# Six fp32 chunks and a stacked fp32r pass in the first layer of a CIN kernel, and another ScalarE order

**Profile.** The page is one execution under the profiler, slowest core; times in us unless marked ns, Lnnn a source line. Parts: engine busy times, 40 slices in busy tenths (PEclk is TensorE's granted clock), DMA queues, the critical chain, the costliest instruction groups (busy, mean ns, idle before and its releaser), DMA issues.

```text
span 1242.6 us, 12955 instructions
## 1 busy us (share of the span) xinstructions
PE 1182.7 (95%) x4208; PEld 789.5 (64%) x4208; DVE 1108.5 (89%) x744; ACT 793.6 (64%) x892; POOL 1041.5 (84%) x483
## 2 busy tenths in 40 slices
PE   0489999999999999999999999999999999999998
PEld 0156666666666666666666666666666666676665
DVE  1279999999999898999999998899999988999895
ACT  1157766766677666576667657667667666757663
POOL 6669999999999888898999988888999988756662
PEclk9789999999999999999999999999999999999999
DMA  7788776787777767667767865767777777675420
GB/s 217 165 188 181 169 174 161 163 183 170 165 153 157 180 139 166 147 148 161 172 163 162 182 152 134 164 154 160 180 168 159 157 156 159 154 155 129 106 51 1
DMA packets 125849, 192.75 MB, mean 155 GB/s; under 512 B 75026, under 2 KB 80470, under 8 KB 113494
## 3 DMA queue, kind: packets, MB, share of 16 engines
q1 hardware_dynamic: 109166, 177.15, 63.0%
q10 hardware_dynamic: 6376, 12.14, 3.8%
q0 software_dynamic: 10240, 2.64, 1.9%
HBM read 179.55 MB, written 12.32 MB: 154 GB/s over the span
## 4 chain that ended last, share of the span: by engine, by line
PE 88%; DMA 3%; DVE 3%; POOL 3%; issue 2%; ACT 1%; SPq 0%; DVEq 0%; ACTq 0%; POOLq 0%
PE z L393 31%; PE z L405 11%; PE z L420 11%; PE z L407 11%; PE z L429 7%; PE z L440 7%; PE z L431 7%; POOL lo L350 2%; DVE prod L634 1%; POOL gathered L339 1%; DMA x_spread<-x_dram 1%; PE z L456 1%; PE z L467 1%; DVE half_prod L643 1%; DMA x_dram<-x 1%
## 5 line engine op out<-in xcount | busy, mean ns | idle before, releaser
L350 POOL TENSOR_TENSOR lo<-prod,hi 128x2048 fp32r<-128x2048 f32 x159 | 735.1, 4624 | 101.7 <-ACT hi L794 62.7
L634 DVE TENSOR_TENSOR prod<-x_slice,x_spread 128x2048 f32<-128x2048 f32 x224 | 511.5, 2284 | 67.1 <-ACT x_slice L784 56.2
L393 PE MATMUL z<-prod,w_sb 128*128 128x512 f32 (+1 forms) x960 | 437.4, 597 | 43.7 <-DVE prod L634 43.7
L794 ACT CAST hi<-prod 128x2048 fp32r<-128x2048 f32 x160 | 305.1, 1907 | 125.1 <-DVE prod L634 124.2
L339 POOL DMA_INDIRECT gathered<-table,idx x320 | 306.1, 957 | 80.8 <-issue 68.1
L393 PEld LDWEIGHTS z<-prod,w_sb 128*128 128x128 f32 (+1 forms) x960 | 183.4, 191 | 228.0 <-issue 216.8
L405 PE MATMUL z<-hi,w_lo 128*128 128x512 f32 x640 | 255.8, 400 | 11.8 <-ACT hi L794 11.8
L407 PE MATMUL z<-hi,w_hi 128*128 128x512 f32 x640 | 253.7, 396 | 0.0
L651 DVE TENSOR_TENSOR half_lo<-half_prod,half_hi 128x1024 fp32r<-128x1024 f32 x192 | 233.6, 1217 | 13.7 <-ACT half_hi L802 11.3
L802 ACT CAST half_hi<-half_prod 128x1024 fp32r<-128x1024 f32 x192 | 194.6, 1014 | 79.7 <-DVE half_prod L643 73.4
L643 DVE TENSOR_TENSOR half_prod<-x_slice,x_spread 128x1024 f32<-128x1024 f32 x192 | 235.4, 1226 | 1.3
(11 more groups left out here) (41 smaller groups left out, 346.1 us busy)
## 6 DMA issues: line engine op xcount, KB each, us to landing
x_spread<-x_dram SPq DMA_DIRECT2D x64, 1024.0 KB, 7.3
x_spread<-x_dram SPq DMA_DIRECT2D x160, 256.0 KB, 4.7
x_rot<-x_dram SPq DMA_DIRECT2D x32, 768.0 KB
x_rot<-x_dram SPq DMA_DIRECT2D x32, 576.0 KB
x_dram<-x ACTq DMA_DIRECT2D x64, 128.0 KB, 4.0
x_left<-x_dram SPq DMA_DIRECT2D x32, 192.0 KB
x_rot<-x_dram SPq DMA_DIRECT2D x32, 192.0 KB
gathered<-table,idx POOLq DMA_INDIRECT x320
```

The source lines that it names most:

```text
L350: nc.gpsimd.tensor_tensor(lo[:, slot], prod[:, PROD_SLOT[at]], hi[:, slot], ALU.subtract).then_inc(lo_made[layer, g], 1)
L393: mm = nc.tensor.matmul(z[layer][:], w, prod[0:rows, slot, k, :], start=(start and k == 0), stop=(stop and c == chunks[-1]))
L634: nc.vector.tensor_tensor(prod[0:ROWS0 if layer == 0 else P, slot, 0:len(chunks), :], left, right, ALU.mult).then_inc(made[layer, g], 1)
L794: nc.scalar.copy(hi[:, slot], prod[:, PROD_SLOT[at]]).then_inc(hi_made[layer, g], 1)
```

**Timings so far.**

| | before |
|---|---|
| median of three runs (range) | 1245.32 us (1244.91 to 1246.36) |
| profiled execution: time, span | 1244.46 us, 1242.6 us |
| busy PE, DVE, ACT, POOL | 1182.7 (95%), 1108.5 (89%), 793.6 (64%), 1041.5 (84%) us |
| DMA moved, mean | 192.75 MB, 155 GB/s |
| chain that ended last | PE 88%, DMA 3%, DVE 3%, POOL 3%, issue 2% |
| DVE product of three layer-1 chunks (120x1536), mean from 300 to 882 us | 1749 ns |
| DVE product of two chunks (128x1024), the same stretch | 1226 ns |
| DVE sum over 128x512, the same stretch | 677 ns |

**Task.**

```python
e = jnp.stack([tbl_f[ids[:, f]] for f in range(39)], axis=1)     # 1024 x 39 x 16
x0 = xk = e
for idx, (W, b) in enumerate(params):                            # 3 layers of 128
    z = relu(jnp.einsum('bhd,bkd,hks->bsd', x0, xk, W) + b[None, :, None])
    if idx != 2:
        xk = z[:, :64, :]
        direct.append(z[:, 64:, :])
    else:
        direct.append(z)
h = jnp.concatenate([jnp.sum(jnp.concatenate(direct, 1), -1), dense_ctx], axis=1)
y = relu(relu(h @ W_top1 + b_top1) @ W_top2 + b_top2) @ W_top3
```

**Modification.** Layer 1's 780 pairs of 39 fields are laid out anew: 128 rows (39 fields times 3, and 11 more) times 6 chunks in fp32, and the last 40 pairs in one extra pass "X". Its 120 rows hold the 40 pairs three times: with the low part of the product against the high weights, the high part against the high weights, and the high part against the low weights, so that one fp32r product covers them. X uses the `half_prod` buffer and the `half_hi` slots, whose order is now worked out over all users. On ScalarE, slices move ahead of the evacuations, and the relus of the top layers stand last in a step; `direct` has two buffers instead of three.

```diff
+REP0, CH0 = 3, 6
+MAIN_ROWS = REP0 * FIELDS
+MORE_ROWS, MORE_DELTA = 11, 17
+ROWS0 = MAIN_ROWS + MORE_ROWS
+X_LEFT, X_RIGHT, X_A, X_B = 11, 29, 4, 10
+X_ROWS = X_A * X_B
+X_ALL = 3 * X_ROWS
...
@@ sync: save_x0 makes 3 transfers (was 2), rotate_x0 9 (was 6) and these:
+                if t > 0:
+                    sp.wait_ge(half_made[0, X], t)
+                for q in range(3):
+                    rows = slice(q * X_ROWS, (q + 1) * X_ROWS)
+                    src = bass.AP(x0_dram, (t * SAVED_ROWS + X_LEFT) * COLS, [[COLS, X_B], [0, X_A], [1, COLS]])
+                    sp.dma_start(x_left[rows, :], src).then_inc(x_left_landed, 16)
+                    src = bass.AP(x0_dram, (t * SAVED_ROWS + X_RIGHT) * COLS, [[COLS, X_B], [COLS, X_A], [1, COLS]])
+                    sp.dma_start(x_right[rows, :], src).then_inc(x_right_landed, 16)
...
@@ tensor
+            def x_pass(s, stop=False):
+                if there(s, 0):
+                    at = (s, 0, X, 0)
+                    pe.wait_ge(half_lo_made[0, X], count_half(at))
+                    nc.tensor.matmul(z[0][:], wx[:], half_hi[0:X_ALL, HALF_SLOT[at], 0, :], start=False,
+                                     stop=stop).then_inc(half_low_used[0, X], 1)
...
             pe.wait_ge(w0_summed, 1)
+            pe.wait_ge(wx_done, 1)
...
-                whole(s, 0, 1, stop=True)
+                whole(s, 0, 1)
+                x_pass(s, stop=True)
...
@@ vector
+            def x_product(s):
...
+                    nc.vector.tensor_tensor(half_prod[0:X_ALL, 0, :], x0_slice[0:X_ALL, SLICE_BANK[at[:3]], :], x_right[:],
+                                            ALU.mult).then_inc(half_made[0, X], 1)
+            def x_lo_part(s):
...
+                    rows = half_hi[0:X_ROWS, HALF_SLOT[at], 0, :]
+                    dve.wait_ge(half_hi_made[0, X], count_half(at))
+                    nc.vector.tensor_tensor(rows, half_prod[0:X_ROWS, 0, :], rows,
+                                            ALU.subtract).then_inc(half_lo_made[0, X], 1)
...
+            nc.vector.tensor_tensor(wxa_sb, wxa_sb, wxb_sb, ALU.add).then_inc(wx_summed, 1)
+            dve.wait_ge(wx_high, 1)
+            nc.vector.tensor_tensor(wx[64:X_ALL, :], wxa_sb[64:X_ALL, :], wx[64:X_ALL, :],
+                                    ALU.subtract).then_inc(wx_low, 1)
...
                 half_lo_part(s - 1, 2, 2, 1)
+                x_product(s)
                 product(s, 0, 1)
+                x_lo_part(s)
...
-                sum_direct2(s - 3)
                 half_product(s, 1, 4, 1)
...
                 half_lo_part(s, 2, 2, 0)
+                sum_direct2(s - 3)
...
@@ scalar, in each step
                 half_hi_part(s - 1, 2, 2, 1)
+                take_slice(s, 0, X)
+                hi_part(s, 1, 0)
+                x_hi_part(s)
                 take_slice(s, 1, 1)
-                hi_part(s, 1, 0)
                 take_slice(s, 1, 2)
                 take_slice(s, 1, 3)
                 half_hi_part(s, 1, 1, 0)
                 hi_part(s, 1, 2)
                 take_slice(s, 2, 0)
+                take_slice(s, 1, 4)
+                half_hi_part(s, 1, 1, 1)
+                take_slice(s, 2, 1)
                 leave(s - 1, 2)
-                half_hi_part(s, 1, 1, 1)
-                take_slice(s, 1, 4)
+                hi_part(s, 2, 0)
                 leave(s, 0)
-                hi_part(s, 2, 0)
-                take_slice(s, 2, 1)
+                take_slice(s, 2, 3)
                 half_hi_part(s, 1, 4, 0)
-                take_slice(s, 2, 3)
                 hi_part(s, 2, 1)
                 take_slice(s, 2, 2)
                 half_hi_part(s, 1, 4, 1)
+                take_slice(s, 2, 4)
+                half_hi_part(s, 2, 2, 0)
+                take_slice(s + 1, 0, 0)
+                take_slice(s + 1, 1, 0)
+                hi_part(s, 2, 4)
+                leave(s, 1)
                 if piece == 0:
                     relu_top1(b, 0)
...
-                take_slice(s, 2, 4)
-                take_slice(s + 1, 0, 0)
-                half_hi_part(s, 2, 2, 0)
-                hi_part(s, 2, 4)
-                take_slice(s + 1, 1, 0)
-                leave(s, 1)
```

More of the change, by code:

```diff
@@ L29 @@
 FETCH_SLOTS = 4
[L34 to L39, removed]
+REP0, CH0 = 3, 6
+MAIN_ROWS = REP0 * FIELDS
+MORE_ROWS, MORE_DELTA = 11, 17
+ROWS0 = MAIN_ROWS + MORE_ROWS
+SAVED_ROWS = 59
+ROW_PARTS = ((0, 0, 32, REP0), (96, 32, FIELDS - 32, REP0))
+X_LEFT, X_RIGHT, X_A, X_B = 11, 29, 4, 10
+X_ROWS = X_A * X_B
+X_ALL = 3 * X_ROWS
 R, C = 8, 16
@@ L56 @@
 BY_VECTOR = [(layer, g) for layer, g in GROUP_LIST if KIND[layer][g] == "V"]
+X = 2
+IN_HALVES = BY_VECTOR + [(0, X)]
 RING = 4
@@ L103, with halves_in_turn @@
                  ((0, 2, 0), (0, 2, 1), (0, 2, 3), (0, 2, 2), (0, 2, 4), (0, 2, 2)))
+def halves_in_turn():
+    slot, before, held, order = {}, {}, {}, []
+    for s in range(TILES + 2):
+        seen = {}
+        for back, layer, g in PRODUCTS if s < TILES else PRODUCTS_LAST[s - TILES]:
+            if there(s - back, layer) and (layer, g) in IN_HALVES:
+                half = seen.get((back, layer, g), back)
+                seen[back, layer, g] = half + 1
+                at = (s - back, layer, g, half)
+                slot[at] = len(order) % HALVES
+                before[at] = order[-1] if order else None
+                held[at] = order[-HALVES] if len(order) >= HALVES else None
+                order.append(at)
+    return slot, before, held
+HALF_SLOT, HALF_BEFORE, HALF_HELD = halves_in_turn()
 def left_factors():
-    uses = [(s - back, layer, g if layer else 0) for s in range(TILES + 2)
+    uses = [(s - back, layer, g if layer or g == X else 0) for s in range(TILES + 2)
             for back, layer, g in (PRODUCTS if s < TILES else PRODUCTS_LAST[s - TILES]) if there(s - back, layer)]
@@ L132, in count, with count_half, build @@
     return at[0] - at[1] + 1
-def count_half(at, half):
-    return HALVES * (at[0] - at[1]) + half + 1
-def build(nc, table, ids, bases, w0a, w0b, w1, w2, w1s, w2s, biases, dense_t, wt1, wt1d, wt2, wt3, out):
+def count_half(at):
+    s, layer, g, half = at
+    return (s - layer) * (1 if g == X and layer == 0 else HALVES) + half + 1
+def build(nc, table, ids, bases, w0a, w0b, wxa, wxb, w1, w2, w1s, w2s, biases, dense_t, wt1, wt1d, wt2, wt3, out):
     ctx = ExitStack()
@@ L152, in build @@
         w0_sb = sb("w0_sb", [ROWS0, CH0, SIZE])
+        wx = sb("wx", [X_ALL, SIZE], F32R)
         w_sb = [None] + [sb(f"w{layer}_sb", [P, NI * NJ - n_split[layer], SIZE]) for layer in (1, 2)]
@@ L167, in build @@
         x0_rot = sb("x0_rot", [ROWS0, CH0, COLS])
+        x_left = sb("x_left", [X_ALL, COLS])
+        x_right = sb("x_right", [X_ALL, COLS])
         x0_spread = sb("x0_spread", [P, 2, NI, COLS])
@@ L183, in build @@
             "p (c n) -> p c n", n=SIZE)
-        direct = sb("direct", [P, 3, COLS])
+        wxa_sb = x2_spread[0:X_ALL, NJ - 1, 0:SIZE]
+        wxb_sb = x2_spread[0:X_ALL, NJ - 1, SIZE:2 * SIZE]
+        direct = sb("direct", [P, 2, COLS])
         direct2 = sb("direct2", [P, 2, COLS])
@@ L201, in build @@
         w0_summed = sem("w0_summed")
+        wx_summed = sem("wx_summed")
+        wx_high = sem("wx_high")
+        wx_low = sem("wx_low")
+        wx_done = sem("wx_done")
         stage_landed = sem("stage_landed")
@@ L211, in build @@
         left_landed = sem("left_landed")
+        x_left_landed = sem("x_left_landed")
+        x_right_landed = sem("x_right_landed")
         rot_landed = [sem(f"rot{g}_landed") for g in range(GROUPS[0])]
@@ L223, in build @@
         high_used = {at: sem(f"high_used{at[0]}{at[1]}") for at in BY_POOL}
[L224 to L228, removed]
+        half_made = {at: sem(f"half_made{at[0]}{at[1]}") for at in IN_HALVES}
+        half_hi_made = {at: sem(f"half_hi_made{at[0]}{at[1]}") for at in IN_HALVES}
+        half_lo_made = {at: sem(f"half_lo_made{at[0]}{at[1]}") for at in IN_HALVES}
+        half_high_used = {at: sem(f"half_high_used{at[0]}{at[1]}") for at in IN_HALVES}
+        half_low_used = {at: sem(f"half_low_used{at[0]}{at[1]}") for at in IN_HALVES}
         x1_ready = sem("x1_ready")
@@ L256, in save_x0 @@
                 sp.wait_ge(rows_gathered[slot], 16 * FETCHES * (t // FETCH_SLOTS + 1))
[L257 to L260, removed]
+                for row, p, k, n in ((0, 0, 0, FETCHES), (FIELDS + QUAD, 0, 1, 4), (FIELDS + 1, BT, 0, 1)):
+                    dst = bass.AP(x0_dram, (t * SAVED_ROWS + row) * COLS,
+                                  [[DIM, P - p], [QUAD * COLS, n], [1, DIM]])
+                    sp.dma_start(dst, gathered[p:P, slot, k:k + n, :]).then_inc(x0_saved[t % 2], 16)
             def rotate_x0(t):
-                sp.wait_ge(x0_saved[t % 2], 32 * (t // 2 + 1))
+                sp.wait_ge(x0_saved[t % 2], 48 * (t // 2 + 1))
                 for g in range(GROUPS[0]):
@@ L267, in rotate_x0 @@
                     c0, n = chunks_of(0, g)[0], len(chunks_of(0, g))
```

(134 more changed lines are left out.)

7 lines of the change are left out of this document (3 added, 4 removed).

**Predicted.** The prediction took TensorE to bound the loop, with GpSimd and VectorE just inside. It summed 1245.3 - 20 (TensorE) + 4 (GpSimd in early steps) + 4 (start) + 1 (scattered waits) to about 1234 us, range 1224 to 1248.

**Effect.** The edit saved 0.54% of the run time.

The kernel takes 1240.97 us (median of 12 runs, 1236.67 to 1244.48) against 1247.21 us (12 runs) for the kernel before, measured beside it: a ratio of 0.9946, 95% interval 0.9936 to 0.9956, about 6 us faster. The profiled executions took 1241.51 and 1244.46 us and differ less, by 2.9 us of span; the kernel before happened to be profiled in an execution faster than all of these 12.

The account below looks back on a forecast made before the run.

Parts of the forecast that it names:

- the exchange on TensorE: Each step on TensorE: one fp32 product (0.86 us) replaced by one fp32r product (0.23), so a step loses 0.63 us.
- the start: Before the first and second tile: more transfers and the longer weight preparation, estimated to cost 4 us more.
- The 20 us that were put to TensorE: Whole loop: 0.63 us less in each of 32 steps, 20 us, if TensorE stays the limit.
- 4 us for that: First steps, without a top piece: GpSimd at 35.1 us lets only about 0.2 of 0.63 us through; some 4 us lost.
- VectorE near 34.4 us: VectorE in each step: near 34.4 us, just inside TensorE's limit, if the ScalarE order no longer makes it wait.
- What it added for the pass: VectorE in each step: loses a product of 1.75 us, gains one of 1.23 and two operations of about 0.65 each.
- The side on which it could have ended otherwise: VectorE keeps about 2 us of waits per step, 36.4 us in twenty steps; kernel near 1262 us; slower by over 0.2%: 0.15.

**Why the prediction was right, and which of its terms was wrong.**

The forecast was about 1234 us, 11 us less than before, within 1224 to 1248; measured were 1240.97 us, 6.2 less than the 1247.21 of the kernel before. The main cause of the gain is the exchange on TensorE, as forecast: one fp32 product of 512 columns goes, one fp32r product comes, and TensorE's step went from 35.29 to 34.64 us (34.66 forecast), in steps with a top piece from 38.64 to 38.01. One fp32 product costs 0.86 us and one fp32r product 0.23, 3.7 times less. The Trainium skill, "FP8 and Floating Point Precision", section "TensorE Precision Notes", gives true fp32 four passes through the array, and the trace's 3.7 fp32r products come near it.

The main cause of the missing gain is the start. The forecast gave it 4 us; it cost 10.5 us by step 3. That term was mis-sized, and by the wrong measure: it counted more transfers, and not their place. Six loads of 80 KB that nothing waits for yet were issued in front of the 1 MB transfer that everything waits for, and with them two transfers of 256 KB, which they held back; the 1 MB landed after 14.00 us instead of 6.90. With the loads issued behind it the largest lag was 4.8 us, and the kernel took 1236.89 us against 1247.76 of the kernel before; with the pass left out the lag was 0.9 us at most, and the kernel took 1227.12. So 5.7 of the 10.5 us are the place of the loads. What is left, 4.8 us, is near the 4 us forecast, and all but 0.9 of it belongs to the pass too; which of its work makes it was not parted. The Trainium skill, "DMA: Bandwidth & Descriptors", section "Queues, rings and completion order", says that each DMA engine takes the descriptors of a ring in order; these transfers are all issued by SP, and their times agree with it.

The 20 us that were put to TensorE counted 32 steps. From step 3 to 31, 28 steps of 0.63 to 0.65 us, the exchange is worth 18.0 us; 14.1 came, so 3.9 were lost, nearly all in the early steps without a top piece. The forecast had allowed 4 us for that, but it named GpSimd, and VectorE did it. That the size came out is luck: GpSimd, with 35.0 us in a step, stands only 0.2 us behind VectorE. The forecast had VectorE near 34.4 us; it needed 35.20. What it added for the pass was right: 0.78 us forecast (1.23 + 2 x 0.65 - 1.75), and 0.78 measured, 2.45 us from start to start for the three new operations less 1.67 for the old product. The base was wrong: the busy share of a long window, 190.37 of 200, makes 33.6 us of a 35.29 us step. In one step of the kernel before, the starts stand as follows:

```profile
604.53 1.23 DVE L643 TENSOR_TENSOR half_prod<-x_slice,x_spread 128x1024 f32<-128x1024 f32 x1
606.82 2.29 DVE L634 TENSOR_TENSOR prod<-x_slice,x_spread 128x2048 f32<-128x2048 f32 x1 [1.05 <-ACT x_slice L784]
...
626.45 1.75 DVE L634 TENSOR_TENSOR prod<-x_slice,x_rot 120x1536 f32<-120x1536 f32 x1
628.12 1.23 DVE L643 TENSOR_TENSOR half_prod<-x_slice,x_spread 128x1024 f32<-128x1024 f32 x1
```

A single wait drew the first two starts apart to 2.29 us, and such a pair stands 1.13 apart without it; so VectorE's queue needed 34.13. The window had taken in the idle time of a step with a top piece: from 500 to 561.88 us VectorE was busy for 57.32 of 61.88 us, in the step shown for 34.20 of 35.29. Two more gaps of 0.12 us, where an operation waits for the one before it on its own engine, close most of the rest: 34.13 + 0.78 + 0.24 = 35.15. With the pass's subtraction left out VectorE let TensorE through at 34.64 us, until GpSimd came up with 35.0; that limit was foreseen, one place too early.

In sum, by the profiles: +10.5 for the start, -18.0 for the exchange, +3.9 for VectorE and +0.7 after step 31 are -2.9 us. The medians differ by 3 us more than these two executions do. The mean granted clock goes with it, but no run shows that it is the cause: it was 0.992 in the profiled execution before and 0.986 in the one after, and of the 12 runs of the kernel after the one at 0.993 took 1236.67 us and the one at 0.984 took 1244.48.

The side on which it could have ended otherwise was real: VectorE waiting about 2 us in each step for ScalarE. With the pass and the two buffers but the old order it lost 2.12 us in a step without a top piece, and the kernel took 1286.33 us, 3.2% more than before; with the buffer's wait taken out as well, 1251.56 in one run, and a step of 35.95 us, still longer than the 35.29 of before. The new order alone, without the pass, took 1249.52 us, 0.2% more than before, and changed nothing but the first steps. So the order earns nothing by itself, and the pass gains nothing without it: it takes from VectorE the waits that TensorE's longer step had hidden.

**What to carry to other kernels.**

When work is taken from the busiest engine, count the next ones by one step's rows from start to start, waits taken out, and not by a window's busy share: the first of them to stand above the new step sets it. Look at each wait that was hidden behind the old limit, since a change of order that is worth nothing before may be what the gain depends on. Put new transfers into a queue behind those that the pipeline is waiting for, and look at what their issue holds back: here, at the fill, where nothing hides them, their place cost 5.7 us of 10.5.

**What was not expected of the hardware.**

A VectorE operation that waits for the one just before it on the same engine begins a little later. In one step of the kernel after, the pass's product waits for the 128x1024 subtraction in front of it and starts 1.25 us after it (at 668.02, the subtraction at 666.77); in the same step an operation that did not wait for such a subtraction started 1.14 us after it (674.94 and 673.80). From 300 to 880 us it is 1.25 to 1.26 in every such pair that waits and 1.13 to 1.14 in every one that doesn't. The kernel before has one such pair in a step, the kernel after four: the pass brings two, and a third arises where the sum no longer stands between a subtraction and the next half product. At 0.12 us each the three are worth 0.36 us, more than half of what the exchange wins on TensorE in a step. In all these pairs the waiting operation also writes the PSUM buffer that the one before it reads, so the wait and the shared buffer are not told apart.
